# Projection units placed in their own pair, front loads in another order, and one expert's row scaling behind the products

## What was changed

Of the front, only the units of the first two chunks remain; the other four of the first pair, and in general units 4 to 7 of each pair, stand at the first four places of FILL in the pair itself, and units 0 to 3 of the next pair at the last four. The last pair thus has four. The load of two shared weight blocks into the projection weights' buffer moves to step 24 of the last pair.

In the front the diagonals are made on ScalarE instead of VectorE; the x tiles are requested one by one, behind more modulation rows; the value weights are requested behind row 13 instead of row 8 and waited for in four parts; the memset of Vb stands ahead of them; the second projection weights and two more wmod blocks are requested eight tiles later; tile 0's statistics and normalisation stand between the modulation rows. VectorE scales the third expert's rows behind the second expert's products instead of ahead of them.

```diff
@@ SyncE
+                e.wait_ge(a_nx, 8)
                 load_wm(16)
                 load_wm(17)
@@ TensorE
                 def project_v(t):
-                    if t == 0:
-                        e.wait_ge(ld_wv, 64)
...
                     for dc in range(DC):
+                        if t == 0 and dc % 2 == 0:
+                            e.wait_ge(ld_wv[dc // 2], 16)
...
-                    if t and t % 4 == 0:
-                        unit(2 * (t // 4 - 1))
-                        unit(2 * (t // 4 - 1) + 1)
+                    if t in (4, 8):
+                        unit(t // 2 - 2)
+                        unit(t // 2 - 1)
                 project_v(NB - 1)
-                unit(6)
-                unit(7)
...
-                nu = 8
+                nu = 4
@@ ScalarE
-                e.wait_ge(v_mod, 6)
-                for t in range(4):
-                    load_x(t)
...
+                for n in range(2 * DC):
+                    e.wait_ge(v_mod, n + 1)
...
+                    e.activation(diag[n % 2][:], identb[:], AF.Identity,
+                                 scale=modc[:, n:n + 1]).then_inc(a_dg, 1)
+                    if n in (5, 7, 10, 11):
+                        load_x((5, 7, 10, 11).index(n))
+                    if n == 10:
+                        e.wait_ge(p_bc, DC)
+                        e.copy(sa_bc[:], S2[0][:]).then_inc(a_bc, 1)
+                    if n == 13:
+                        spread_of(0)
+                        normal(0, xt[0][:])
+                for t in range(4, NXT):
+                    load_x(t)
@@ VectorE
                 for n in range(2 * DC):
                     modulate(n)
-                    if n == 0:
-                        e.wait_ge(d_id, 16)
-                    if n >= 2:
-                        e.wait_ge(p_bc, n - 1)
-                    e.wait_ge(v_mod, n + 1)
-                    e.tensor_scalar_mul(diag[n % 2][:], identb[:],
-                                        modc[:, n:n + 1]).then_inc(v_dg, 1)
+                    if n == 11:
+                        e.wait_ge(ld_x[0], 16)
+                        stats(0, xt[0])
...
                 for fc in range(FC):
                     g = fc * NTC
-                    u = 8 * (fc + 1)
+                    u = 8 * fc + 4
...
                     keep_z(g)
-                    if more:
-                        keep_unit(u)
+                    keep_unit(u)
                     if fc:
                         scale_z(g - 1)
-                    side_work(g)
-                    if more:
-                        keep_unit(u + 1)
+                    keep_unit(u + 1)
                     scale_z(g)
                     keep_z(g + 1)
-                    if more:
-                        keep_unit(u + 2)
-                    side_work(g + 1)
-                    if more:
-                        keep_unit(u + 3)
+                    keep_unit(u + 2)
+                    side_work(g)
+                    keep_unit(u + 3)
...
                     if ex in SLICED:
                         products("s", ex)
-                        if ex + 1 < E8:
+                        if 1 < ex < E8 - 1:
                             scale_rows(ex + 1)
                     products("e", ex)
-                    if ex == 0:
-                        scale_rows(1)
+                    if ex < 2:
+                        scale_rows(ex + 1)
@@ GpSimd
-                e.wait_ge(v_mod, 8)
-                for i in range(4):
-                    e.dma_start(wv[:, i * 2048:(i + 1) * 2048],
-                                wv_h.ap()[:, i * 2048:(i + 1) * 2048]
-                                ).then_inc(ld_wv, 16)
-                load_qk(0)
-                e.dma_start(gwb[:], gw_h.ap()).then_inc(d_gw, 16)
                 e.memset(Vb[:].rearrange("p (b w) -> p b w", w=VW)
                          [:, :, 64:128], 1.0).then_inc(g_one, 1)
-                load_qk(1)
...
+                e.wait_ge(v_mod, 13)
+                for i in range(4):
+                    e.dma_start(wv[:, i * 2048:(i + 1) * 2048],
+                                wv_h.ap()[:, i * 2048:(i + 1) * 2048]
+                                ).then_inc(ld_wv[i], 16)
+                load_qk(0)
...
+                    if t == 8:
+                        load_qk(1)
...
-                        if fc == 7:
-                            e.wait_ge(p_u, 8 * FC)
-                            load_sh(e, 4)
-                            load_sh(e, 5)
+                    if i % NPAIR == 24 and fc == FC - 1:
+
+                        e.wait_ge(p_u, 8 * FC)
+                        load_sh(e, 4)
+                        load_sh(e, 5)
```

More of the change, by code:

```diff
@@ L250, in build_nc @@
         ld_x = [sem(f"ld_x{i}") for i in range(NXT)]
-        ld_wv = sem("ld_wv")
+        ld_wv = [sem(f"ld_wv{i}") for i in range(4)]
         ld_qk = [sem(f"ld_qk{i}") for i in range(2)]
@@ L269, in build_nc @@
             "p_T", "a_T", "p_v", "a_v", "p_u", "v_u", "g_one", "v_eps"))
-        v_dg, p_bc, a_bc, g_ones = (sem(n) for n in (
-            "v_dg", "p_bc", "a_bc", "g_ones"))
+        a_dg, p_bc, a_bc, g_ones = (sem(n) for n in (
+            "a_dg", "p_bc", "a_bc", "g_ones"))
         p_s, a_exp, g_sel, p_pv, v_za, v_zb = (sem(n) for n in (
@@ L464, in _ @@
                     v, c = n // DC, n % DC
-                    e.wait_ge(v_dg, n + 1)
+                    e.wait_ge(a_dg, n + 1)
                     for hf in range(2):
@@ L815, in normal @@
                                  ).then_inc(a_nx, 1)
+                for n in range(2 * DC):
+                    e.wait_ge(v_mod, n + 1)
+                    if n == 0:
+                        e.wait_ge(d_id, 16)
+                    if n >= 2:
+                        e.wait_ge(p_bc, n - 1)
+                    e.activation(diag[n % 2][:], identb[:], AF.Identity,
[10 more added lines that the diff above has]
+                    load_x(t)
+                e.wait_ge(p_bc, 2 * DC)
+                e.wait_ge(v_eps, 2)
+                e.activation(ca_bc[:], S2[1][:], AF.Identity, bias=onec[:]
+                             ).then_inc(a_bc, 1)
                 def keep_hT(t):
@@ L834, in _ @@
                 for t in range(NB):
-                    spread_of(t)
-                    normal(t, xt[t % NXT][:])
+                    if t:
+                        spread_of(t)
+                        normal(t, xt[t % NXT][:])
                     if t + NXT < NB:
@@ L1004, in _ @@
                     modulate(n)
-                    if n == 0:
-                        e.wait_ge(d_id, 16)
-                    if n >= 2:
-                        e.wait_ge(p_bc, n - 1)
-                    e.wait_ge(v_mod, n + 1)
-                    e.tensor_scalar_mul(diag[n % 2][:], identb[:],
-                                        modc[:, n:n + 1]).then_inc(v_dg, 1)
+                    if n == 11:
+                        e.wait_ge(ld_x[0], 16)
+                        stats(0, xt[0])
                 for t in range(NB + 1):
-                    if t < NB:
+                    if 0 < t < NB:
                         e.wait_ge(ld_x[t % NXT], 16 * (t // NXT + 1))
@@ L1019, in _ @@
                         by_row(t - 1, ca_bc)
[L1020 to L1024, removed]
+                    if t in (6, 10):
+                        keep_unit(t // 2 - 3)
+                        keep_unit(t // 2 - 2)
                 def keep_z(g):
@@ L1074, in _ @@
                     g = fc * NTC
-                    u = 8 * (fc + 1)
+                    u = 8 * fc + 4
                     more = fc + 1 < FC
                     keep_z(g)
-                    if more:
-                        keep_unit(u)
+                    keep_unit(u)
                     if fc:
                         scale_z(g - 1)
-                    side_work(g)
-                    if more:
-                        keep_unit(u + 1)
+                    keep_unit(u + 1)
                     scale_z(g)
                     keep_z(g + 1)
-                    if more:
-                        keep_unit(u + 2)
-                    side_work(g + 1)
-                    if more:
-                        keep_unit(u + 3)
+                    keep_unit(u + 2)
+                    side_work(g)
+                    keep_unit(u + 3)
                     scale_z(g + 1)
-                    side_work(g + 2)
                     keep_z(g + 2)
@@ L1096, in _ @@
                         keep_unit(u + 4)
+                    side_work(g + 1)
+                    if more:
                         keep_unit(u + 5)
+                    side_work(g + 2)
                     scale_z(g + 2)
-                    side_work(g + 3)
                     if more:
                         keep_unit(u + 6)
+                    side_work(g + 3)
                     keep_z(g + 3)
@@ L1286, in plus_row @@
                     e.tensor_add(dst, xn[k % 2][:], row[:]).then_inc(g_h, 1)
+                e.wait_ge(v_mod, 13)
```

(2 more changed lines are left out.)

## What the kernel has to compute

```python
mod = (silu(c) @ wmod).reshape(8, 6, 1, 1024)
sa, ca, ga, sb, cb, gb = (mod[:, i] for i in range(6))  # ga, gb kept off zero
h = layernorm(x) * (1 + ca) + sa                        # x: [8, 2048, 1024]
x = x + ga * attention(h)                               # 16 heads of 64, causal
h = layernorm(x) * (1 + cb) + sb
x = x + gb * ffn(h)
# attention: k, q, v = W h; softmax(q k / 8) v; W_O
# ffn: shared swiglu (1024 -> 2048 -> 1024) on all tokens, plus one of
# 8 experts of the same size for each token (argmax of the gate), rows
# scaled by the sigmoid of the gate's top value
```

## The kernel as it stood

| what | value |
|---|---|
| time, median of 3 runs | 1559.61 us (1551.9 to 1561.23) |
| the profiled execution's own time | 1561.44 us |
| its span, slowest core (5) | 1559.9 us |
| spans of all cores | 1533.5 to 1559.9 us |
| TensorE (PE) busy | 1396.4 us, 90% |
| PE waiting in 0 to 60 us for the diagonals | 41.8 us |
| PE waiting in 60 to 166 us for GpSimd's hb | 18.6 us |
| PE waiting for ring loads, 700 us to the end | 25.4 us (10.9 + 9.1 + 5.4) |

### Its profile

The page is one execution under the profiler, slowest core; times in us unless marked ns, Lnnn a source line. Parts: engine busy times, 40 slices in busy tenths (PEclk is TensorE's granted clock), DMA queues, the critical chain, the costliest instruction groups (busy, mean ns, idle before and its releaser), DMA issues.

```text
span 1559.9 us, 23780 instructions; the slowest of 8 cores (1533.5 to 1559.9 us)
## 1 busy us (share of the span) xinstructions
PE 1396.4 (90%) x8080; PEld 720.3 (46%) x8080; DVE 586.5 (38%) x974; ACT 539.9 (35%) x799; POOL 375.6 (24%) x516
## 2 busy tenths in 40 slices
PE   3398999999999886799898999999999999999875
PEld 2244333333332344344465566476485575664432
DVE  6554556566443486123131232232231322322211
ACT  0355787888787755111201111111022021111110
POOL 2243122121211166511211221121212202211310
PEclk9999999999998997899998999999999999999987
DMA  9820243442122397997967969889899789797893
GB/s 272 231 68 1 75 116 88 116 128 76 28 41 55 63 308 233 140 180 158 172 118 161 182 129 175 164 166 158 168 172 167 152 174 186 133 177 155 158 166 96
DMA packets 66658, 222.49 MB, mean 143 GB/s; under 512 B 11616, under 2 KB 11632, under 8 KB 66544
## 3 DMA queue, kind: packets, MB, share of 16 engines
q0 software_dynamic: 42320, 142.67, 52.5%
q1 hardware_dynamic: 19616, 65.73, 12.8%
q10 hardware_dynamic: 4608, 12.58, 2.4%
HBM read 315.30 MB, written 33.61 MB: 224 GB/s over the span
## 4 chain that ended last, share of the span: by engine, by line
PE 73%; DMA 11%; issue 5%; ACT 5%; DVE 4%; POOL 2%; ACTq 0%; DVEq 0%; SPq 0%; POOLq 0%; another core or an unknown queue 0%
PE S L677 31%; PE ut L730 9%; PE z L730 7%; PE ut L486 7%; PE S L545 6%; DMA ring<-wrt 5%; PE z L569 5%; PE z L574 3%; DMA wf<-wmod 3%; PE S L504 3%; ACT PT L865 3%; DMA y<-XR,il_s 1%; DVE xw L1111 1%; DMA y<-xw 1%; DVE st L980 1%
## 5 line engine op out<-in xcount | busy, mean ns | idle before, releaser
L677 PE MATMUL S<-XgT,ring 128*128 128x384 bf16 x2048 | 342.3, 330 | 19.2 <-DMA ring<-wrt 10.9
L911 ACT ACTIVATE sil<-S 128x384 f32<-128x384 f32 (+2 forms) x240 | 109.4, 456 | 714.8 <-PE S L677 697.6
L1207 DVE TENSOR_TENSOR act<-sil,S 128x384 bf16<-128x384 f32 (+2 forms) x240 | 122.3, 510 | 443.5 <-PE S L677 423.8
L677 PEld LDWEIGHTS S<-XgT,ring 128*128 128x128 bf16 x2048 | 201.2, 99 | 158.6 <-issue 31.3
L677 PE MATMUL S<-Hb,shw 128*128 128x256 bf16 (+1 forms) x1792 | 229.6, 291 | 9.1 <-DVE act L1207 9.0
L865 ACT ACTIVATE PT<-S 128x1024 bf16<-128x1024 f32 x224 | 212.7, 1031 | 40.0 <-PE S L545 39.4
L305 POOL DMA_DIRECT2D ring<-wrt x192 | 102.6, 537 | 468.1 <-PE S L677 393.5
L677 PEld LDWEIGHTS S<-Hb,shw 128*128 128x128 bf16 x1792 | 175.7, 98 | 62.8 <-issue 17.1
L1317 POOL TENSOR_SCALAR_AFFINE_SELECT PT<-PT 128x256 bf16<-128x256 bf16 x128 | 69.5, 551 | 304.8 <-ACT PT L865 252.2
L545 PE MATMUL S<-Qb,Kb 64*128 64x512 bf16 (+3 forms) x640 | 115.8, 356 | 13.3 <-ACT PT L865 11.2
L486 PE MATMUL ut<-Hb,wqk 128*128 128x512 bf16 x512 | 120.3, 379 | 0.0
(11 more groups left out here) (112 smaller groups left out, 1268.2 us busy)
## 6 DMA issues: line engine op xcount, KB each, us to landing
ring<-wrt POOLq DMA_DIRECT2D x192, 512.0 KB, 14.3
wm<-wmod SPq DMA_DIRECT2D x32, 512.0 KB, 4.8
shw<-wsh POOLq DMA_DIRECT2D x24, 512.0 KB, 11.6
wf<-wmod SPq DMA_DIRECT2D x16, 512.0 KB, 12.0
xt<-x ACTq DMA_DIRECT2D x16, 512.0 KB, 5.9
xw<-x SPq DMA_DIRECT2D x16, 512.0 KB, 5.1
y<-xw SPq DMA_DIRECT2D x16, 512.0 KB, 4.8
XR<-y SPq DMA_DIRECT2D x16, 512.0 KB
```

Source lines behind the costliest of these rows:

```text
L677: mm = e.matmul(out, w[:, m * 1024 + dc * 128: m * 1024 + (dc + 1) * 128], rhs, start=(dc == 0), stop=(dc == DC - 1), skip_group_check=True)
L911: e.activation(sil[q % 2][:, 0:n], S2[q % 2][:, 0:n], AF.Silu).then_inc(a_sl, 1)
L1207: e.tensor_mul(act[:, a0 + ic * n:a0 + (ic + 1) * n], sil[q % 2][:, 0:n], S2[q % 2][:, 512:512 + n]).then_inc(v_act, 1)
```

## Timing with the edit

The kernel now needs 1.1% less time.

The changed kernel takes 1543.82 us in the median of 13 runs; the ratio to the kernel before, run beside it, is 0.9885 (95% interval 0.9853 to 0.9916), so 1.15% less, about 18 us of 1560. Four of the 13 runs, 1574 to 1674 us, had the cores of one die at a lower clock, and the ratio leaves such runs out. The profiled execution took 1542.12 us, its slowest core (4) 1540.2 us, against 1559.9 us for the slowest core (5) before.

The account below looks back on a forecast made before the run. TensorE was taken to bound all three changed stretches, each differently, waiting for data at the front. Terms -20 - 7 + 0 + 3 - 4 = -28 us took 1559.6 to about 1532 us, range 1519 to 1546 us.

Parts of the forecast that it names:

- the front's loads: Front: with loads reordered, last modulation row at about 34 us, first value projection 16 us later; projection ends 20 us earlier.
- four units taken out of the front: From 72 to 163 us, four of TensorE's eight projection units, about 1.73 us each, leave: 7 us less.
- the last pair that received them: Last pair of attention: four added units fill idle time and restore the clock: 0 us, perhaps 1 either way.
- new waits in the other pairs: Other pairs of attention: same number of units, but shortly before the scores needing them; 3 us of new waits allowed.
- the expert's row scaling: Second expert: scaling rows afterwards removes TensorE's 6.4 us standstill, weight loads take 2 us back; gain 4 us.
- the strongest way to slower: Late units hold scores 5 us in seven pairs, value weights no earlier, last pair grows 7 us: about 1591 us.
- the next limit: Front: value weights (4.2 MB) then limit the first projection, since about 16 MB must have moved: some 54 us.

## Looking back

### Why the prediction was partly wrong

The direction was right and the size was not: 28 us (1.8%) were forecast, and the ratio of 0.9885 (0.9853 to 0.9916) is about 18 us. The sum was -20 us for the front's loads, -7 for four units taken out of the front, 0 for the last pair that received them, +3 for new waits in the other pairs, -4 for the expert's row scaling. Between the median moments of the eight cores, the front (both of its terms) gave -29.4 us, the seven other pairs +14.6, the last pair +0.9, and what follows attention -0.1: -14.0 us, of whose shortfall of 14 us against the sum the pairs make 11.6 and the row scaling 3.9.

- **The main cause of the shortfall: the first seven of attention's eight pairs of heads grew by 14.6 us, from 326.6 to 341.2 us on the median core, where 3 us were allowed.** The step that failed is this allowance. The forecast saw the mechanism (units, the projections of 512 tokens to queries or keys, now come shortly before the scores that need them) but gave its size without following VectorE's queue; as the strongest way to slower it named 5 us a pair, and 2.1 us a pair were measured. The change puts the keys of the second chunk of 512 tokens at a pair's last place, four steps before the scores that read them. TensorE finishes that unit in time; its copy then stands on VectorE behind side work (modulation rows for later stages), which the change itself moved there, and four copies of sums. The scores wait, 1.25 us at the start of the second pair. The Trainium skill's page PSUM — Partial Sum Buffer, section "Engine vs sequencer instructions", says that VectorE's queue is strictly first in, first out; the trace agrees, with the copy at 189.17 us starting directly behind the last copy of sums at 188.72 us. TensorE's waits for copied keys are 8.5 us in the seven pairs, and there were none before.
- Three runs show that this is the cause. With the units, their copies and the side work among these put back, and the front's loads and the expert's scaling as changed, the pairs took 326.4 us. With every unit one place earlier, so that the unit at the last place is needed twelve steps later, they took 328.0 us, with no wait for copied keys. With the units as changed and only the last side work of each pair moved behind the copies, they took 330.8 us, with 5.6 us of such waits. So the side work ahead of the copy makes 10.4 of the 14.6 us, but only because a unit that is needed at once stands behind it.
- A part of it is clock, which the forecast had not counted in these pairs at all, where the trace before showed 1.00. Behind the wait of 1.25 us the granted clock was 0.57 for the next 4 us; over the seven pairs of the slowest core it was 0.98 and came back to 1.00 when the side work was moved. The second to the sixth pair of that core (columns: length, then PE, PEld, DVE, ACT and POOL busy, PE clock, DMA share, GB/s):

```profile
182.00:232.70 50.70, 46.90 (x223) 15.17 (x226) 29.63 (x52) 37.87 (x48) 9.58 (x17) 0.97 0.37 105
232.70:280.80 48.10, 45.18 (x223) 14.92 (x226) 28.90 (x49) 37.44 (x48) 9.25 (x17) 1.00 0.38 110
280.80:329.00 48.20, 44.78 (x212) 14.50 (x215) 29.11 (x49) 37.58 (x48) 8.60 (x16) 0.96 0.36 101
329.00:380.00 51.00, 46.90 (x222) 15.35 (x225) 29.68 (x46) 37.65 (x49) 9.31 (x18) 0.97 0.32 92
380.00:428.00 48.00, 45.18 (x222) 14.84 (x224) 21.90 (x34) 37.53 (x49) 9.20 (x18) 1.00 0.10 23
```

An estimate from these rows: 0.03 of 50.7 us, 0.04 of 48.2 us and 0.03 of 51.0 us are about 5 us of full clock; the fall cost that much if TensorE had work throughout, and less otherwise. No run changed the clock alone.

- The front's loads were right in size, in part by luck. The first value projection starts 20.7 us earlier (72.7 to 52.0 us), and with only the front and the third expert's scaling changed the front ends 18.6 us earlier, against 20 forecast. The steps were off in opposite ways: the last modulation row was to start at about 34 us and the projection 16 us behind it, and on the slowest core they start at 37.53 and 50.81 us, 13.3 us apart; that the change also takes tile 0's statistics and normalisation ahead of the last rows was not in the sum. The value weights are four loads of 512 KB, 2.1 MB and not the 4.2 MB of the forecast. That they would be the next limit is seen on five of the eight cores, as waits of 0.4 to 4.6 us inside the first projection; the other three have none. On the slowest core:

```profile
37.53 1.23 DVE L963 SCALAR_TENSOR_TENSOR wf<-wf,c_bc 128x1024 f32<-128x1024 f32 x1 [1.63 <-DMA wf<-wmod]
```

```profile
50.81 4.01 PE L506 MATMUL S<-wv,Hb 128*128 128x512 bf16 x11 [0.22 <-issue]
59.45 1.86 PE L506 MATMUL S<-wv,Hb 128*128 128x512 bf16 x4 [4.63 <-DMA wv<-wv]
```

- Taking the units out of the front was undersized: with them put back the front ended at 145.0 us, with them moved at 134.2 us, so 10.8 us against 7. Four units of about 1.73 us are 6.9 us. Two of them stood behind the last value projection, where 3.9 us became 1.0; the other two stood between the projections, whose end came 7.9 us earlier. There TensorE's waits for the rows that GpSimd finishes shrank as well, from 9.6 to 9.7 us on every core to 7.2 to 7.3 us on seven and 4.7 on one; what ties them to the units was not tried.
- The last pair was right: 44.6 us became 45.5, with four units more, where no change was forecast. They fill idle time, and the clock rose from 0.89 to 1.00 on the slowest cores.
- The expert's row scaling was right in its stage, but its 4 us were read on the slowest core and are uneven between cores. The stretch from the second expert's first activation to the next slice's took 83.8 us in the mean of the cores and then 80.7, on the two slowest cores 88.2 and 80.2; before, four cores took 85 to 89 us there and four 79 to 81. But behind attention as a whole the median core gained nothing (1014.1 and 1014.0 us), while the slowest core gained 9.5 us. That is why the time, which is the slowest core's, fell by about 18 us where the median core's stages sum to -14.0 us. In the mean of the cores what follows attention even took 2.1 us longer, for the 3 us were lost again in two other stretches: from the first expert's first activation to the next slice's (73.2 to 75.7 us) and from the last expert's first activation to the end (100.4 to 102.9 us). What makes these longer is open; before, single cores of one execution differed by 25 us behind attention.

### What to carry to other kernels

When work is moved closer to its consumer, follow it through every engine that handles it: TensorE had the unit done in time, and the copy on another engine's queue, behind work that nobody was waiting for, made the lateness. When such work moves, look at what else the same edit moves on that queue. Put the copy that a bottleneck waits for ahead of side work, and give the slot next to the consumer to a piece that is needed later. A gain on the median core and a gain on the slowest one are two numbers; a term that differs between cores is worth more, or less, than its mean.

### What the runs showed of the hardware

The granted clock fell inside a stretch in which TensorE was busy nearly throughout. Stretches of the kernel after, around the start of the second pair, where the scores waited 1.25 us until 190.01 us:

```profile
186.00:190.00 4.00, 1.80 (x9) 0.51 (x7) 3.55 (x9) 0.38 (x1) 1.05 (x3) 1.00 0.83 220
190.00:194.00 4.00, 3.99 (x16) 1.20 (x17) 0.72 (x2) 3.12 (x4) 0.00 (x0) 0.57 0.56 173
194.00:198.00 4.00, 3.96 (x21) 1.13 (x20) 3.38 (x6) 3.42 (x5) 0.25 (x1) 1.00 0.00 0
```

From 186 to 190 us TensorE was busy 1.80 of 4 us, at full clock (2.4 GHz); in the next 4 us it was busy 3.99 us at a mean of 0.57, so mostly at 1.2 GHz, and did 16 matmuls where the 4 us after that have 21. So a wait was paid a second time, behind its end, in a row that shows an engine fully busy. It was not so behind every wait: on this core the clock was 0.97, 0.96 and 0.97 in the second, fourth and fifth pair, whose starts have waits for keys of 1.25, 1.48 and 1.25 us, and 1.00 in the third and sixth, with waits of 1.06 and 1.08 us. With the side work moved behind the copies, the longest such wait was 0.7 us and the slowest core's clock 1.00 over all seven pairs.
